# Gathered token rows in four quarters, turned on VectorE: a cross-attention and mixture-of-experts layer on one core

## The chip, the cores and the metric

The program runs on one core of a Trainium2 chip. The metric is the device time of one execution in microseconds (us); lower is better. Three runs of the kernel before gave 7022.52, 7029.73 and 7030.64 us, so the median is 7029.73. All arithmetic that ends in an output is fp32, with products of matrices done in parts on TensorE.

## The reference

`x` is 4 x 1024 tokens of width H = 1024. Two blocks are added to it, one after the other. The output has the shape of `x`.

```python
x = x + xattn(layernorm(x), ctx)        # ctx is (4, 1024, 1024)
x = x + ffn(layernorm(x), ...)

def xattn(x, weight):
    xq = quant_dequant_act_1x128(x)      # fp8 rounding, a scale per 128 columns of a row
    wq = quant_dequant_weight_128x128(weight)
    return einsum('emk,enk->emn', xq, wq)

def ffn(x, ...):                         # T = 4096 tokens, E = 32 experts, top K = 8, I = 512
    scores = sigmoid(x @ router_w)
    # 8 groups of 4 experts; the sum of the two best scores (+ bias) ranks the groups,
    # 4 groups are masked, and the 8 best experts of the rest are taken
    tkw = 2.5 * chosen_scores / chosen_scores.sum()
    routed = sum over the 8 chosen e of tkw[e] * (silu(x @ w_gate[e]) * (x @ w_up[e])) @ w_down[e]
    shared = (silu(x @ sw_gate) * (x @ sw_up)) @ sw_down      # inner width 1024
    return routed + shared
```

## The kernel before, in words

**First part (to about 960 us).** 32 tiles of 128 tokens go through layer norm, quantisation, the product with the context and the router's logits. The normed rows are stored to a table `tokens` in HBM, and x after attention to `out`. The loop is `phase_a`, and each engine has its own step function in it. The change touches nothing inside it.

**Second part (from about 960 us).** All expert work is one series of tiles of 128 slots. Each slot holds a token's number and a weight, in the HBM table `slots`, in which slot s of tile t stands at row s * LT + t. The shared expert is cut into two sets of inner width 512 (`SH` = 2), so the first 64 tiles are the 32 token tiles, twice, with weight 1. Then come the tiles of the 32 routed experts, each expert padded to whole tiles; their number is only known on the chip. Every tile does the same:

1. GpSimd loads the tile's 128 slots into `idx_g` (`load_idx`, L390) and again into `idx_s`, which has the weights and the addresses for the output.
2. GpSimd gathers 128 rows of `tokens`, 4 KB each, by one indirect DMA (`gather`, L393) into one of two buffers, `row_in_t[0]` and `row_in_t[1]`. Partition s gets the row of slot s.
3. TensorE transposes the 128 x 1024 block in eight matmuls with the identity into two PSUM banks (`gathered`, L1082, which calls `transposes`, L1020).
4. ScalarE copies the banks to `xT_hi`, rounded to the type that TensorE takes in one pass (`gathered_hi`, L571). VectorE subtracts that from the banks and gets the rest, `xT_lo` (`gathered_lo`, L789).
5. TensorE does the gate product and the up product, 8 blocks of three 128x512 matmuls each: high by high, high by low, low by high (`products`, L1025 to L1027). The weights are in such parts too.
6. ScalarE makes SiLU of the gate bank (L598), VectorE multiplies it with the up bank into `hid` (L804), TensorE transposes `hid` (four, L1130), and ScalarE and VectorE split it into `hT_hi` (L613) and `hT_lo` (L812).
7. The down product (24 matmuls) of a tile runs one tile later, behind the up product and the transposes of the next gathered rows. ScalarE scales its banks by the slot weights into `row_out` (L585), and GpSimd adds them to `out` by an indirect DMA with an add (`scatter`, L422).

TensorE's order in tile t is thus: gate(t), up(t), transposes of the rows of t+1, down(t-1), transposes of hid(t). When a set of weights ends, its three matrices are split again: ScalarE makes `w_hi` (L491) and VectorE `w_lo` (L672) from `w_raw`, four parts of 128x1024 for each matrix. SP loads `w_raw` (2 MB for each matrix, one DMA) as soon as the former contents are split.

**The order is written out by hand for each engine**, with semaphores. GpSimd's step for tile t (`tile_step`, L397) is: wait for the indices of t+2 and for the transposes of t (`s_xT`), gather t+2, wait until gather t+1 has landed, load the indices of t+3, wait for `row_out` of t-1 (`s_y`), scatter it, wait until that scatter has landed, load `idx_s` for t+1.

**Routing runs beside the tiles.** VectorE works out the choice of experts and the slot of each choice between its duties for tiles 0 to 21 (`scores_1` to `tables`); the longest pieces are four calls of `numbered` (L946 to L949). Then GpSimd copies 8 rows of numbers for each of 32 token tiles (L459, L460) and writes them to `slots` by eight indirect DMAs each (L464), one token tile ahead of each of its steps for tiles 22 to 53. This is called the slot stage here.

## Time and profile before

| | us |
|---|---|
| median of three runs | 7029.73 |
| profiled execution | 7032.61 |
| its span, first to last instruction | 7031.1 |
| TensorE matmuls busy | 6519.9 |
| TensorE weight loads busy (beside the matmuls) | 5419.1 |
| VectorE busy | 2122.5 |
| ScalarE busy | 1952.2 |
| GpSimd busy | 1879.5 |

A busy time is the union of an engine's instructions. The matmuls are pipelined, one starting before the one ahead has left, so what a matmul costs is read from the distance between starts, not from its duration. A DMA is shown twice: by the time that its issue takes on the engine, and by the time from issue to landing. "Idle before" names what an engine waited for, and costs nothing where the engine is not the one that sets the end.

### The profile page before, as it was taken

Reading aid. Unit: us, or ns where it says so; the run is one execution under the profiler, and the core shown is the slowest. Engines: PE = TensorE matmul, PEld = TensorE weight load, DVE = VectorE, ACT = ScalarE, POOL = GpSimd, SP = SyncE. Lnnn points to the kernel's source line nnn. Section 1 sums busy time; section 2 is a strip of 40 time slices with the busy share of each in tenths; the row PEclk is TensorE's granted clock in tenths of the full one; section 3 lists DMA queues with packets and bytes.
Section 4 is the critical chain, followed back from the end, with each engine's and each line's share of the span. In section 5 each row is a group of like instructions: output and inputs, shape, how many; then the busy total and the mean of one; then the engine's idle time right before and its main releaser. Section 6 shows DMA issues by size and latency. Waiting matters only on the chain.

```text
span 7031.1 us, 101076 instructions
## 1 busy us (share of the span) xinstructions
PE 6519.9 (93%) x30883; PEld 5419.1 (77%) x30885; DVE 2122.5 (30%) x3479; ACT 1952.2 (28%) x3474; POOL 1879.5 (27%) x1907
## 2 busy tenths in 40 slices
PE   0666799988989999999999999999999999999998
PEld 0555678777778888888888888888888888888887
DVE  2777863511112221223222222132222323233121
ACT  2344432112112222223222223232232323233221
POOL 1433322255542222222222222222222222222221
PEclk9877899999999999999999999999999999999999
DMA  1122242223223343434333334343444435344232
GB/s 57 71 73 72 78 138 60 51 52 86 48 58 95 83 96 72 96 96 131 96 96 94 94 96 116 75 120 87 114 109 105 131 81 158 96 131 131 60 60 54
DMA packets 235017, 635.56 MB, mean 90 GB/s; under 512 B 45454, under 2 KB 45456, under 8 KB 234960
## 3 DMA queue, kind: packets, MB, share of 16 engines
q0 software_dynamic: 135888, 387.30, 25.7%
q1 hardware_dynamic: 99072, 247.62, 10.3%
q8 instruction: 20, 0.33, 0.0%
q14 instruction: 37, 0.30, 0.0%
HBM read 424.46 MB, written 210.34 MB: 90 GB/s over the span
## 4 chain that ended last, share of the span: by engine, by line
PE 78%; issue 8%; POOL 5%; DVE 4%; DMA 3%; ACT 1%; POOLq 0%; DVEq 0%; ACTq 0%
PE bank L1025 24%; PE bank L1027 24%; PE bank L1026 24%; PE bank L1020 4%; POOL slots L464 3%; DMA out_dram<-row_out,idx_s 3%; PE bank L1130 2%; ACT w_hi L499 1%; DVE w_raw L661 1%; DVE w_lo L679 1%; POOL w_raw L365 0%; POOL scr L394 0%; PE bank L1049 0%; DVE w_raw L747 0%; DVE amax L742 0%
## 5 line engine op out<-in xcount | busy, mean ns | idle before, releaser
L1025 PE MATMUL bank<-w_hi,xT_hi 128*128 128x512 f32 x5856 | 2343.2, 400 | 152.4 <-DVE xT_lo L765 143.1
L1027 PE MATMUL bank<-w_hi,xT_lo 128*128 128x512 f32 x5856 | 2302.4, 393 | 0.0
L1026 PE MATMUL bank<-w_lo,xT_hi 128*128 128x512 f32 x5856 | 2299.1, 393 | 0.0
L1025 PEld LDWEIGHTS bank<-w_hi,xT_hi 128*128 128x128 f32 x5856 | 1113.8, 190 | 381.5 <-DVE xT_lo L765 98.0
L1027 PEld LDWEIGHTS bank<-w_hi,xT_lo 128*128 128x128 f32 x5856 | 1111.7, 190 | 239.6
L1026 PEld LDWEIGHTS bank<-w_lo,xT_hi 128*128 128x128 f32 x5856 | 1115.3, 190 | 220.8
L422 POOL DMA_INDIRECT out_dram<-row_out,idx_s x334 | 543.5, 1627 | 2276.4 <-ACT row_out L585 2190.6
L1025 PE MATMUL bank<-w_hi,hT_hi 128*128 128x512 f32 x2672 | 1077.0, 403 | 5.9 <-issue 5.9
L1026 PE MATMUL bank<-w_lo,hT_hi 128*128 128x512 f32 x2672 | 1047.7, 392 | 0.0
L1027 PE MATMUL bank<-w_hi,hT_lo 128*128 128x512 f32 x2672 | 1047.5, 392 | 0.0
L804 DVE TENSOR_TENSOR hid<-bank,silu 128x512 f32<-128x512 f32 x334 | 230.5, 690 | 2559.8 <-PE bank L1027 2559.7
L571 ACT ACTIVATE xT_hi<-bank 128x512 fp32r<-128x512 f32 x670 | 365.8, 596 | 1735.8 <-PE bank L1020 1735.8
L585 ACT ACTIVATE row_out<-bank,idx_s 128x512 f32<-128x512 f32 x668 | 459.8, 688 | 1277.3 <-PE bank L1027 1277.3
L391 POOL DMA_DIRECT2D idx_s<-slots x336 | 195.9, 583 | 1905.3 <-DMA out_dram<-row_out,idx_s 1857.4
L812 DVE TENSOR_TENSOR hT_lo<-bank,hT_hi 128x512 fp32r<-128x512 f32 x334 | 230.4, 690 | 1406.2 <-ACT hT_hi L613 1406.2
L598 ACT ACTIVATE silu<-bank 128x512 f32<-128x512 f32 x334 | 199.8, 598 | 1461.5 <-PE bank L1027 1461.5
L672 DVE TENSOR_TENSOR w_lo<-w_raw,w_hi 128x1024 fp32r<-128x1024 f32 x408 | 472.7, 1219 | 382.1 <-ACT w_hi L491 382.1
L1027 PEld LDWEIGHTS bank<-w_hi,hT_lo 128*128 128x128 f32 x2672 | 505.3, 189 | 106.9
L1025 PEld LDWEIGHTS bank<-w_hi,hT_hi 128*128 128x128 f32 x2672 | 507.6, 190 | 100.7 <-issue 6.2
L1026 PEld LDWEIGHTS bank<-w_lo,hT_hi 128*128 128x128 f32 x2672 | 507.7, 190 | 94.1
L1020 PE MATMUL bank<-ident,scr 128*128 128x128 f32 x2936 | 399.3, 281 | 172.6 <-ACT scr L522 90.9
L1020 PEld LDWEIGHTS bank<-ident,scr 128*128 128x128 f32 x2936 | 350.5, 144 | 230.5 <-DMA scr<-tokens,idx_g 91.4
(174 smaller groups left out, 3999.6 us busy)
## 6 DMA issues: line engine op xcount, KB each, us to landing
w_raw<-in_L_ffn_w_gate_dram SPq DMA_DIRECT2D x32, 2048.0 KB, 9.6
w_raw<-in_L_ffn_w_up_dram SPq DMA_DIRECT2D x32, 2048.0 KB, 12.0
w_raw<-in_L_ffn_w_down_dram SPq DMA_DIRECT2D x32, 2048.0 KB, 7.9
tokens<-scr POOLq DMA_DIRECT2D x33, 512.0 KB, 4.2
w_raw<-in_ctx_dram SPq DMA_DIRECT2D x32, 512.0 KB, 4.4
w_raw<-in_x_dram SPq DMA_DIRECT2D x32, 512.0 KB, 3.5
out_dram<-row_out POOLq DMA_DIRECT2D x32, 512.0 KB, 2.9
idx_g<-slots POOLq DMA_DIRECT2D x337, 1.0 KB, 3.5
```

Of the source, the lines that this page charges most:

```text
L422: pool.indirect_dma_start(out=out[:, :], out_offset=bass.IndirectOffsetOnAxis(ap=idx_s[m][:, 0:1].bitcast(U32), axis=0), in_=row_out_t[m], ...
L464: pool.indirect_dma_start(out=slots[:, :], out_offset=bass.IndirectOffsetOnAxis(ap=stage_rows[:, k:k + 1].bitcast(U32), axis=0), in_=stage ...
L571: act.activation(xT_hi[:, 4 * c:4 * c + 4, :], v3(bank[c][:], 4, P), ACT.Copy).then_inc(s_xhi, 1)
L585: act.activation(row_out_t[m][:, c * 512:(c + 1) * 512], bank[6 + c][:], ACT.Copy, scale=idx_s[m][:, 1:2].bitcast(F32)).then_inc(s_y, 1)
L598: act.activation(silu[:], bank[2][:], ACT.Silu).then_inc(s_silu, 1)
L672: v.tensor_tensor(w_lo[:, c, part], w_raw[:, c, part], w_hi[:, c, part].bitcast(F32), ALU.subtract).then_inc(s_wlo[c], 1)
L804: v.tensor_tensor(hid[:], bank[3][:], silu[:], ALU.mult).then_inc(s_h, 1)
L812: v.tensor_tensor(hT_lo[:], v3(bank[5][:], 4, P), hT_hi[:].bitcast(F32), ALU.subtract).then_inc(s_hlo, 1)
L1020: last = pe.transpose(dst[:, k * P:(k + 1) * P], src[:, (4 * c + k) * P:(4 * c + k + 1) * P], ident[:])
L1025: pe.matmul(dst, xs[0], ws[0], start=first, stop=False)
L1026: pe.matmul(dst, xs[0], ws[1], start=False, stop=False)
L1027: return pe.matmul(dst, xs[1], ws[0], start=False, stop=last)
```

## The change

Rows are no longer gathered whole. A gathered row is read as four quarters of 256 values, and each partition group of 32 gets one quarter: partition q * 32 + j holds quarter q of the rows of slots 4j to 4j+3, one beside another. Four indirect DMAs do that, each with its own column of indices; an index is 4 * token + q, worked out by GpSimd from the four slots in `idx_g` and the constant `quarter` (a partition's number shifted right by five). `idx_g` is loaded by a DMA whose source is the tile's 128 tokens broadcast to the four groups.

One VectorE instruction, `transpose`, turns all 32x32 blocks of the 128 x 1024 block and writes `row_tr`, from which ScalarE and VectorE then make `xT_hi` and `xT_lo`. The token axis comes out in the order r * 32 + j for slot 4j + r, and `idx_s` is loaded in the same order. The width axis comes out as q * 256 + k * 32 + i on partition q * 32 + i, so the gate and up weights are loaded in the same order, by four DMAs for each matrix. There is one row buffer instead of two. The gather of tile t+2 waits for VectorE's turn of tile t+1. VectorE's turn is the first thing in its step: in the step of tile t it turns the rows of t+1 and then makes hid(t).

GpSimd's step for tile t is now: wait for the indices of t+2 and for the turn of t+1, scale the indices, gather t+2 by four DMAs, load the indices of t+3, in the slot stage write one token tile's slots, check that the scatter of t-2 has landed, load `idx_s` for t, wait for `row_out` of t-1, scatter it. It no longer waits for the scatter that it has just issued.

```diff
+LOADS = (16 * QB, 16 * QB, 16)
-        row_in_t = [scr[:, 5 + n, :] for n in range(2)]
+        row_in = scr[:, 5, :]
+        row_tr = scr[:, 6, :]
...
+            def by_quarters(c, rows):
+                of = rows.rearrange("(q k i) n -> q i k n", q=QB, i=QP)
+                for q in range(QB):
+                    sp.dma_start(chunk(c, I)[q * QP:(q + 1) * QP], of[q]).then_inc(s_raw[c], 16)
...
-            slot_tiles = slots.rearrange("(p t) two -> p t two", p=P)
+            slot_tiles = slots.rearrange("(p t) two -> two t p", p=P)
+            slot_blocks = slots.rearrange("(j r t) two -> r j t two", r=QB, j=QP)
+            token_quarters = tokens.rearrange("t (q n) -> (t q) n", q=QB)
...
-            def gather(n):
-                pool.indirect_dma_start(out=row_in_t[n], out_offset=None, in_=tokens[:, :],
-                                        in_offset=bass.IndirectOffsetOnAxis(ap=idx_g[n][:, 0:1].bitcast(U32), axis=0)).then_inc(s_gath[n], 16)
+            def load_idx_g(n, t):
+                of = slot_tiles[0:1, bass.ds(t, 1), :].rearrange("one t p -> (one t p)")
+                with nc.allow_non_contiguous_dma(reason="four indices per partition"):
+                    pool.dma_start(idx_g[n][:], of.unsqueeze(0).to_broadcast([QB, P])).then_inc(s_idx_g[n], 16)
+
+            def gather(n, places):
+                pool.tensor_scalar(idx_q[n][:], idx_g[n][:], float(QB), quarter[:, 0:1], ALU.mult, ALU.add).then_inc(s_idx_q, 1)
+                pool.wait_ge(s_idx_q, places)
+                pool.sem_inc(s_passed)
+                for r in range(QB):
+                    pool.indirect_dma_start(out=row_in[:, r * QH:(r + 1) * QH], out_offset=None, in_=token_quarters,
+                                            in_offset=bass.IndirectOffsetOnAxis(ap=idx_q[n][:, r:r + 1].bitcast(U32), axis=0)).then_inc(s_gath[n], 16)
...
                 pool.wait_ge(s_idx_g[n], it * 16 + 32)
-                pool.wait_ge(s_xT, it * 4 + (2 * n + 2))
+                pool.wait_ge(s_tr, it * 2 + (n + 2))
                 pool.sem_inc(s_passed)
-                gather(n)
-
-                pool.wait_ge(s_gath[1 - n], it * 16 + (16 + 16 * n))
...
+                gather(n, it * 2 + (n + 3))
+                load_idx_g(1 - n, it * 2 + (n + 3))
+                if meanwhile is not None:
+                    meanwhile()
+                added(it, n)
+                if not isinstance(t, int) or t > 1:
+                    load_idx(idx_s[n], t, s_idx_s[n])
                 if not isinstance(t, int) or t > 0:
                     scatter(it, n)
...
             def scatter(it, n):
...
-                pool.wait_ge(s_add[m], it * 16 + 16 * n)
-                pool.sem_inc(s_passed)
-                load_idx(idx_s[m], it * 2 + (n + 1), s_idx_s[m])
...
+                for h in range(2):
+                    tile_step(i + first, h, lambda: place(h))
...
             def gathered_hi(k):
+                act.wait_ge(s_tr, k + 1)
                 for c in range(2):
-                    act.wait_ge(s_xT, k * 2 + (c + 1))
-                    act.activation(xT_hi[:, 4 * c:4 * c + 4, :], v3(bank[c][:], 4, P), ACT.Copy).then_inc(s_xhi, 1)
+                    act.activation(xT_hi[:, 4 * c:4 * c + 4, :], v3(row_tr[:, c * 512:(c + 1) * 512], 4, P), ACT.Copy).then_inc(s_xhi, 1)
...
+                act.wait_ge(s_up, t + 1)
                 gathered_hi(t + 1)
...
+            def turned(n, rows):
+                v.wait_ge(s_gath[n], rows)
+                v.transpose(row_tr.rearrange("p (k r j) -> p r k j", k=KB, r=QB), row_in.rearrange("p (r k i) -> p r k i", r=QB, k=KB)).then_inc(s_tr, 1)
...
             def tile(it, n):
                 t = it * 2 + n
                 early = isinstance(t, int)
+                v.wait_ge(s_xlo, t * 2 + 2)
+                v.sem_inc(s_passed)
+                turned((n + 1) % 2, it * 64 + (64 + (n + 1) // 2 * 64))
...
-            def gathered(n, k, rows):
-
-                pe.wait_ge(s_gath[n], rows)
-                for c in range(2):
-                    transposes(bank[c], row_in_t[n], c, s_xT)
...
-                gathered(1 - n, t + 1, it * 16 + (16 + 16 * n))
                 if not first or n > 0:
                     down(t - 1, set_was)
```

## Rows read from the trace of the kernel before

**Rows 1.** The page, part 4: the chain that ended last, share of the span by line.

```profile
PE bank L1025 24%; PE bank L1027 24%; PE bank L1026 24%; PE bank L1020 4%; POOL slots L464 3%; DMA out_dram<-row_out,idx_s 3%; PE bank L1130 2%; ACT w_hi L499 1%; DVE w_raw L661 1%; DVE w_lo L679 1%; POOL w_raw L365 0%; POOL scr L394 0%; PE bank L1049 0%; DVE w_raw L747 0%; DVE amax L742 0%
```

**Rows 2.** Busy time by stage: stretch, length, busy by engine, clock, DMA share, GB/s.

```profile
985.00:1380.00 395.00, 386.47 (x1821) 320.58 (x1821) 192.54 (x374) 79.02 (x132) 78.49 (x82) 0.99 0.29 66
...
2070.00:7018.00 4948.00, 4939.98 (x23456) 4115.58 (x23454) 1179.26 (x1501) 1352.16 (x2060) 1081.48 (x1118) 1.00 0.41 99
```

**Rows 3.** Waits of TensorE, 1400 to 2057 us: total us, times, longest.

```profile
PE bank L1020 <- DMA scr<-tokens,idx_g: 75.0, 31, 9.1
```

**Rows 4.** Timeline, 4000 to 4042 us: start, duration, engine, line, operation.

```profile
4001.62 0.60 ACT L598 ACTIVATE silu<-bank 128x512 f32<-128x512 f32 x1 [4.73 <-PE bank L1027]
...
4006.87 1.03 PE L1020 MATMUL bank<-ident,scr 128*128 128x128 f32 x8
...
4007.66 0.48 PE L1025 MATMUL bank<-w_hi,hT_hi 128*128 128x512 f32 x1
...
4007.97 0.40 PE L1026 MATMUL bank<-w_lo,hT_hi 128*128 128x512 f32 x1
...
4019.30 0.60 ACT L598 ACTIVATE silu<-bank 128x512 f32<-128x512 f32 x1 [4.73 <-PE bank L1027]
```

**Rows 5.** The same timeline, VectorE; in brackets idle time before, and its end's cause.

```profile
4007.14 0.69 DVE L804 TENSOR_TENSOR hid<-bank,silu 128x512 f32<-128x512 f32 x1 [9.52 <-PE bank L1027]
```

**Rows 6.** Timeline of GpSimd, one step of the slot stage.

```profile
1633.81 0.59 POOL L391 DMA_DIRECT2D idx_s<-slots  x1 [5.21 <-DMA out_dram<-row_out,idx_s]
...
1634.53 0.20 POOL L460 COPY stage_picks<-scr 128x16 int32 x1
1635.56 1.00 POOL L464 DMA_INDIRECT slots<-stage_picks,stage_rows  x1 [0.82 <-POOL stage_picks L460]
...
1645.80 1.00 POOL L394 DMA_INDIRECT scr<-tokens,idx_g  x1 [0.30 <-issue]
1646.77 0.62 POOL L391 DMA_DIRECT2D idx_g<-slots  x1
1647.70 1.63 POOL L422 DMA_INDIRECT out_dram<-row_out,idx_s  x1 [0.30 <-issue]
1654.28 0.59 POOL L391 DMA_DIRECT2D idx_s<-slots  x1 [4.95 <-DMA out_dram<-row_out,idx_s]
```

**Rows 7.** Timeline, slot stage, GpSimd and VectorE at the same time.

```profile
1615.86 1.58 POOL L464 DMA_INDIRECT slots<-stage_picks,stage_rows  x1 [0.31 <-issue]
1617.75 1.96 POOL L464 DMA_INDIRECT slots<-stage_picks,stage_rows  x1 [0.30 <-issue]
...
1615.39 4.63 DVE L672 TENSOR_TENSOR w_lo<-w_raw,w_hi 128x1024 fp32r<-128x1024 f32 x4 [5.67 <-ACT w_hi L491]
```

**Rows 8.** DMA issues of the whole span: count, KB each, median us to landing.

```profile
idx_g<-slots POOLq DMA_DIRECT2D x337, 1.0 KB, 3.5
...
scr<-tokens,idx_g POOLq DMA_INDIRECT x336, 4.3
...
tile_sets<-set_i POOLq DMA_DIRECT2D x2, 1.5 KB, 8.2
```

**Rows 9.** Line L452, the issue of tile_sets: duration in ns, min/median/max.

```profile
L452 POOL DMA_DIRECT2D tile_sets<-set_i x2: 779/792/805, 1388.8 to 1389.6; - x2
```

**Rows 10.** Timeline of VectorE around one piece of numbered.

```profile
1344.38 0.69 DVE L812 TENSOR_TENSOR hT_lo<-bank,hT_hi 128x512 fp32r<-128x512 f32 x1 [3.41 <-ACT hT_hi L613]
...
1356.75 0.69 DVE L804 TENSOR_TENSOR hid<-bank,silu 128x512 f32<-128x512 f32 x1
```

**Rows 11.** The chain of waits in order of time: start, us, what.

```profile
963.02 7.58 DMA idx_g<-slots
```

**Rows 12.** Timeline of GpSimd: the slot stage's first and last gather, of 32.

```profile
1410.34 1.00 POOL L394 DMA_INDIRECT scr<-tokens,idx_g  x1 [0.30 <-issue]
...
2057.83 1.00 POOL L394 DMA_INDIRECT scr<-tokens,idx_g  x1 [0.30 <-issue]
```

**Rows 13.** Timeline of GpSimd, its last row.

```profile
7025.48 0.57 POOL L391 DMA_DIRECT2D idx_s<-slots  x1 [5.25 <-DMA out_dram<-row_out,idx_s]
```

More of the change, by code:

```diff
@@ L36 @@
 PARTS = 4
+QB = 4
+QP = P // QB
+QH = H // QB
+LOADS = (16 * QB, 16 * QB, 16)
 CP = CH // PARTS
@@ L111, in xattn_moe_program @@
         stage_picks = sb("stage_picks", [P, 2 * TOPK], I32)
-        idx_g = [sb(f"idx_g{n}", [P, 2], I32) for n in range(2)]
+        idx_g = [sb(f"idx_g{n}", [P, QB], I32) for n in range(2)]
+        idx_q = [sb(f"idx_q{n}", [P, QB], I32) for n in range(2)]
+        quarter = sb("quarter", [P, 1])
+        quarter_i = sb("quarter_i", [P, 1], I32)
         idx_s = [sb(f"idx_s{n}", [P, 2], I32) for n in range(2)]
@@ L175, in xattn_moe_program @@
         s_add = [sem("s_add0"), sem("s_add1")]
-        s_xT = sem("s_xT")
+        s_idx_q = sem("s_idx_q")
+        s_quarter = sem("s_quarter")
+        s_tr = sem("s_tr")
         s_xhi = sem("s_xhi")
@@ L315, in _ @@
                     rows = src.rearrange("e k n -> (e k) n")[bass.ds(e * src.shape[1], src.shape[1]), :]
-                    sp.dma_start(chunk(c, src.shape[2]), rows.rearrange("(k p) n -> p k n", p=P)).then_inc(s_raw[c], 16)
+                    if c < 2:
+                        by_quarters(c, rows)
+                    else:
+                        sp.dma_start(chunk(c, H), rows.rearrange("(k p) n -> p k n", p=P)).then_inc(s_raw[c], 16)
         @block.gpsimd
@@ L387, in _ @@
             phase_a(pool, pool_step)
-            slot_tiles = slots.rearrange("(p t) two -> p t two", p=P)
+            slot_tiles = slots.rearrange("(p t) two -> two t p", p=P)
+            slot_blocks = slots.rearrange("(j r t) two -> r j t two", r=QB, j=QP)
+            token_quarters = tokens.rearrange("t (q n) -> (t q) n", q=QB)
             def load_idx(dst, t, done):
-                pool.dma_start(dst[:], slot_tiles[:, bass.ds(t, 1), :].rearrange("p t two -> p (t two)")).then_inc(done, 16)
@@ L411, in tile_step, with added @@
                 if not isinstance(t, int) or t > 0:
                     scatter(it, n)
+            def added(it, n):
+                after(pool, s_add[n], it * 16)
+                pool.sem_inc(s_passed)
             def scatter(it, n):
@@ L416, in scatter @@
                 pool.wait_ge(s_y, it * 4 + 2 * n)
-                if n == 0:
-                    after(pool, s_add[0], it * 16)
-                else:
-                    after(pool, s_add[1], it * 16)
                 pool.sem_inc(s_passed)
@@ L423, in scatter @@
                                         in_=row_out_t[m], in_offset=None, compute_op=ALU.add).then_inc(s_add[m], 16)
-                pool.wait_ge(s_add[m], it * 16 + 16 * n)
-                pool.sem_inc(s_passed)
-                load_idx(idx_s[m], it * 2 + (n + 1), s_idx_s[m])
             for n in range(2):
-                load_idx(idx_g[n], n, s_idx_g[n])
+                load_idx_g(n, n)
                 load_idx(idx_s[n], n, s_idx_s[n])
+            pool.wait_ge(s_clo, 2 * KB * B)
+            pool.wait_ge(s_norm_st, 16 * TT)
+            pool.wait_ge(s_idx_g[0], 16)
+            pool.wait_ge(s_quarter, 2)
+            gather(0, 1)
+            load_idx_g(0, 2)
             for n in range(2):
                 pool.wait_ge(s_x1_st[n], 16 * (TT // 2))
-            pool.wait_ge(s_norm_st, 16 * TT)
-            for n in range(2):
-                pool.wait_ge(s_idx_g[n], 16)
-                gather(n)
-            pool.wait_ge(s_gath[0], 16)
-            load_idx(idx_g[0], 2, s_idx_g[0])
+            pool.wait_ge(s_idx_g[1], 16)
+            pool.wait_ge(s_tr, 1)
+            gather(1, 2)
             first = ROUTE_STEPS // 2 + 1
@@ L456, in _, with place @@
             with pool.Fori(0, TT // 2) as i:
-                for h in range(2):
+                def place(h):
                     after(pool, s_slot_st, i * (32 * TOPK) + h * (16 * TOPK))
@@ L475, in _ @@
                         tile_step(it, n)
+            added(pairs, 0)
             scatter(pairs, 0)
-            for s, more in ((s_add[0], 0), (s_add[1], 0), (s_idx_g[0], 32), (s_idx_g[1], 16), (s_idx_s[0], 16), (s_idx_s[1], 16), (s_gath[0], 16), (s_gath[1], 16)):
-                pool.wait_ge(s, pairs * 16 + more)
+            for s, more in ((s_add[0], 0), (s_add[1], 0), (s_idx_g[0], 32), (s_idx_g[1], 16), (s_idx_s[0], 0), (s_idx_s[1], 0), (s_gath[0], 64), (s_gath[1], 64)):
+                pool.wait_ge(s, pairs * (64 if more == 64 else 16) + more)
                 pool.sem_inc(s_passed)
@@ L485, in root, with split_hi @@
                 act.activation(sd[k][:], sm[k][:, 0:1], ACT.Sqrt).then_inc(s_sqrt[k], 1)
-            def split_hi(c, loaded, parts=range(PARTS)):
-                act.wait_ge(s_raw[c], loaded)
+            def split_hi(c, set_no, parts=range(PARTS)):
+                act.wait_ge(s_raw[c], set_no * LOADS[c] + LOADS[c])
                 for s in parts:
@@ L788, in gathered_lo @@
                     v.wait_ge(s_xhi, k * 2 + (c + 1))
-                    v.tensor_tensor(xT_lo[:, 4 * c:4 * c + 4, :], v3(bank[c][:], 4, P),
+                    v.tensor_tensor(xT_lo[:, 4 * c:4 * c + 4, :], v3(row_tr[:, c * 512:(c + 1) * 512], 4, P),
                                     xT_hi[:, 4 * c:4 * c + 4, :].bitcast(F32), ALU.subtract).then_inc(s_xlo, 1)
```

27 lines of the change are left out of this document (12 added, 15 removed).

## The prediction

> **What bounds the kernel now.** I read the chain of waits first. The three matmul lines L1025 to L1027 hold 24% of it each and TensorE's transposes at L1020 4%; GpSimd's slot writes (L464) and the scatter's landing have 3% each, everything else less [rows 1]. The table by stage then says where. Between 2070 and 7018 us TensorE is busy 4939.98 of 4948 us at a granted clock of 1.00; between 985 and 1380 us 386.47 of 395 [rows 2]. In both, time leaves only if an instruction leaves TensorE. The stage between, where GpSimd writes the slot table, differs: its list of waits has 31 waits of TensorE's transposes for gathered rows, 75.0 us [rows 3]. There the DMA-issuing work of GpSimd sets the pace.
>
> One tile of the steady stage: from SiLU to SiLU 17.68 us (4019.30 - 4001.62). The eight transposes start at 4006.87, the first matmul of the down product at 4007.66, the second at 4007.97 [rows 4]. The tile's 72 matmuls otherwise start every 0.228 us: 17.68 - 1.10, less about 0.4 for the four transposes of hid, over 71.
>
> **TensorE's part.** Eight transposes and the slow start of the matmul behind them take 4007.97 - 4006.87 = 1.10 us; without them one matmul stands there, 0.23. Gain 0.87 us per tile, period 16.81. Bounds: 0.79 (to the next start only) and 1.03 (the busy time of the eight). There are 334 tiles (336 gathers [rows 8], two of them ahead of the end): 22 before the slot stage, 32 in it (256 slot writes, 8 each), 280 after.
>
> **Does something else come last in a steady tile?** Put up(t)'s end at U; hid (L804) starts at U+0.1. The row of L804 [rows 5] has 9.52 us idle before it, so in a 17.68 us period DVE had ended hT_lo 8.15 after the last hid, that is at U+8.3, and at U+7.4 without the transposes. The new order on DVE: transpose of tile t+2, then hid(t+1) at U+16.9. Behind the DVE transpose thus wait hid, xT_lo and all that PE does with them. The trace has no DVE transpose. Nearest row: the 128x1024 subtraction, 4.63 us for four, 1.16 each [rows 7]; I take 1.3. Ends: 0.69, a 512-column operation [rows 5], and 4.63, as if it were four passes. Even the upper end fits into the 9.5 us of cover, and into the 4.9 left when four split parts (4.63) stand there. Behind it xT_lo has a lead of its own: two halves of 0.69 behind hid, with ScalarE's copies beside them, end at about U+2.6, and PE needs it at U+5.9 (24 matmuls of the down product, 5.5, and 0.4). Cost on the path: nothing.
>
> Reading SBUF instead of PSUM (L571, L789): same sizes, no change taken.
>
> GpSimd: the single row buffer allows the next gather only after the transpose, U+8.8. It then issues the scale (0.2 and the 0.83 us wait that the trace has between the last staging copy at 1634.53 and the first slot write at 1635.56: 1.03), and four gathers. An indirect DMA costs the same for 8-byte slots as for 4 KB rows (0.97 and 1.00) and they follow at 1.28 (eight in 1645.80 - 1635.56) [rows 6], so 3 x 1.28 + 0.97 = 4.81. Landing: 4.3 from issue now [rows 8], so 3.3 after the last one. Rows are there at U+17.9; DVE wants them at U+24.2 (the next U+7.4). Cover 6.3 us. The index load (issued at about U+14.6) is wanted at U+25.6: cover 11.0. Scatter: no path.
>
> Index load: 512 four-byte values with a broadcast instead of 128 pairs. Landing now 3.5 us for 128 pairs; the nearest row with single four-byte values, tile_sets with 384, takes 8.2 [rows 8]. By count that is 18 ns for each value beyond 128, hence 3.5 + 384 x 0.018 = 10.5 as one end, 3.5 as the other; tile_sets writes HBM, this one reads it as the 3.5 does, so I take 6, under the 11.0. Cost nothing, but this cover is the thinnest.
>
> Weight loads in quarters: SP issues 4 for 1. A raw buffer is loaded as soon as its split is done and is wanted when the set ends. All of the steady stage's idle time on TensorE is 8 us [rows 2], so today's loads cost next to nothing; SP has no other work. I take nothing; what they add in traffic is part of rival B.
>
> Steady gain: 278 tiles x 0.87 = 241.9 us (the first two tiles behind the slot stage still follow GpSimd).
>
> **Before the slot stage.** 22 x 0.87 = 19.1. DVE's longest routing pieces run here: from hT_lo's end at 1345.07 to hid at 1356.75 without idle, 11.7 us [rows 10]. With 1.3 more: U+7.4+11.7+1.3 = U+20.4, hid done at U+21.1 and xT_lo at U+22.5, where PE wants it at U+16.8+5.9 = U+22.7. Just covered; with the upper end of the transpose the four such tiles lose some 3 us each. Start of the stage: the first index load lands after 7.58 us [rows 11]. New: about 2 more for the index load, 1.0 scale, 3.8 for three more gathers, 1.3 transpose, less some 1 of PE transposes: 7 later (3 to 20). Net gain 12.
>
> **The slot stage.** GpSimd's tile now: 11.1 for staging and eight slot writes, 1.28 gather, 0.92 index load and gap, 1.63 scatter, then 5 waiting for it to land [rows 6]. First and last gather: 2057.83 - 1410.34 over 31 steps = 20.89 each [rows 12]. New, without the wait: 1.03 + 4.81 + 0.85 (index load; 0.62 for 128, 0.79 for 384 [rows 6, 9]) + 11.10 (1634.40 to the last write's end) + 0.59 (idx_s) + 0.30 + 1.63 = 20.3. The trace has the price of DVE beside it: two slot writes took 1.58 and 1.96 instead of 0.97 while DVE subtracted SBUF from SBUF for 4.63 us [rows 7], 1.6 us in 4.63. The xT_lo subtraction (1.3 us) now has two SBUF inputs too: 0.45 a tile. The stage's splits are worth 0.4 a tile today (20.89 against the undisturbed 1654.28 - 1633.81 = 20.47) [rows 6, 12]. That makes 21.1. The first gather of the stage now stands ahead of the slot writes, 11 us earlier, at about 1400 in this timeline; 32 x 21.1 = 675 later, at 2075, comes the gather of the first tile behind the stage, and its gate product after 1.03 + 4.81 + 3.3 + 1.3 + 2.6 = 13 more: 2088. Today that product stands at 2057.83 + 11.1 (4.3 landing, 0.87, 5.5 and 0.4 on TensorE) + 17.7 = 2086.6. Loss 2. The removed wait of 5 pays for three gathers, no more. Ends of the step: 20.3 and 23.3 (rival A).
>
> Here the Trainium skill, "SBUF — State Buffer", section "Who interferes with whom", says that a DVE instruction with two SBUF inputs contends with a GpSimd instruction that reads SBUF, and that a `tensor_tensor` should leave descriptor generation alone (which it calls inferred). This trace agrees with the first half, and its 1.58 and 1.96 us speak against taking the second for all indirect DMAs. By the second half alone the step would be 20.65 and the total 14 us lower.
>
> **End.** The last scatter is no longer followed by a 0.57 us index load with its landing: it starts at 7025.48 [rows 13], the span ends at 7031.1. Gain 5.5.
>
> **Sum**, against the profiled execution (7032.6 around a span of 7031.1): 7032.6 - 12 + 2 - 241.9 - 5.5 = 6775. The runs' median, 7029.7, lies 2.9 below: 6772.
>
> **Rivals.**
> A. GpSimd pays by the value: the index load costs four times 0.62, 2.5 instead of 0.85, and the split subtractions hit four gathers too: step 23.3, +2.2 x 32 = +70: 6842. For it: 0.62 to 0.79 as values triple. Against: that slope gives 0.85. Chance 0.14.
> B. The single buffer uncovers landings. TensorE's longest wait for a gather was 9.1 us, its mean 75.0 / 31 = 2.4 [rows 3], so a disturbed landing came some 6.7 late; with four DMAs in place of one, for rows and weights, half again, 10. That is 4 over the 6.3 of cover, once per set of 32: +124: 6896. Against: TensorE idles 8 us in the whole steady stage. Chance 0.09.
> C, the slow side. The index load becomes the pace. Its place: the load is issued behind the gathers and the next gather waits for it. It decides from a landing of 11.0 us on (1.03 + 4.81 + landing = 16.8); at 11.9 all of the 0.87 is lost, and each further microsecond costs about 300. By engine instead of by count: tile_sets is 24 values on each of 16 DMA engines (8.2 us), index pairs 8 (3.5): 0.29 us a value. Spread over sixteen engines the new load is 32 values, 3.5 + 24 x 0.29 = 10.5; over four it is 128: 38 us, a period of 44 and some 15,800 us in all. At a moderate 15 us: period 20.8, 6775 + 4 x 300 = 7975. Against: the 8.2 us are writes to HBM. Chance 0.06.
> The Trainium skill, "DMA: Bandwidth & Descriptors", section "Rules for kernel authors", says that an outermost zero-stride broadcast of c copies confines a DMA to at most c engines, and that single elements each take a descriptor. The new load's source is such a broadcast of four; no run shows it yet.
> D. The change doesn't bring what it says: TensorE only waits for xT_lo where it transposed, 7030. Against: xT_lo's lead of 3.3 us. Chance 0.03.
>
> **Numbers.** My forecast 0.68: 6772. The four rivals have 0.32. Faster by over 0.2% (14 us; less can't be told from no change here): forecast, A and B, 0.91; within: 0.03; slower: 0.06. Range: below, 0.1 more per tile from the transposes (1.03 end: -48) is unlikely in full, a step of 20.3 is -26: 6730. Above, A and half of B: 6860.
>
> **What would show it.** Right: steady SiLU-to-SiLU 16.8, no L1020 from gathered rows, DVE transposes near 1.3 us starting right behind hT_lo, GpSimd's slot step near 21 with no wait for the scatter's landing. Wrong: TensorE idle before L1025 for xT_lo in the steady stage (B, C); in C GpSimd's scale sits idle for "DMA idx_g". The forecast is wrong above all if the index load lands later than 11 us, or if the indirect DMAs of 1 KB rows cost other than 1.28 each.

## The result, and the profile after

The changed kernel takes 6804.19 us (median of four runs, 6797.96 to 6806.41) where the kernel before, on the same chip, takes 7030.00 (7022.52 to 7030.64): a ratio of 0.968, 95% interval 0.9664 to 0.9695. The forecast was 6772 in a range of 6730 to 6860. So the direction and the mechanism held, and 32 us of gain are missing.

The profiled execution took 6797.96 us around a span of 6796.4. Where did the time go? One instruction a tile, the SiLU (L598 before, L636 now), cuts both spans into the same pieces. Each piece is the difference of two starts in the timeline:

| piece | before | after | difference | forecast |
|---|---|---|---|---|
| start to the first SiLU | 987.73 | 992.65 | +4.9 | +7 |
| tiles 0 to 22 | 396.71 | 379.55 | -17.2 | -19.1 |
| tiles 22 to 56, slot stage | 707.74 | 733.58 | +25.8 | +2 |
| tiles 56 to 333, steady | 4897.36 | 4653.58 | -243.8 | -241.9 |
| last SiLU to the end | 41.56 | 37.04 | -4.5 | -5.5 |
| sum | | | -234.7 | -257.5 |

The profiled execution is thus 23 us above the sum of the forecast's steps (6775), almost all of it in the slot stage. The other 9 lie in which execution was profiled: this one was 6.2 below its median, that of before 2.9 above. In the six versions below that have the quarters and whose start is as here or nearly so, the first SiLU comes at 994.0 to 995.7 us and tiles 0 to 22 take 381.4 to 383.7; here it is 992.65 and 379.55, so the first two pieces of this execution are together 5 to 7 us better than there.

Part of that difference is TensorE's clock. TensorE now idles 20.21 us before its first gate matmul, where it idled 3.67 and 1.49 before. The granted clock from 985 to 1040 us was 1.00 before, 0.95 in this execution, and 0.88 to 0.91 in those others; in one of them (the version with half the slot writes) matmuls of the first tile start 0.43 us apart instead of 0.23, and the tile takes 19.09 us instead of 15.38. The forecast had no term for this.

**Steady stage.** The table by stage of the kernel after (columns as in [rows 2]) answers to [rows 2]:

```profile
985.00:1380.00 395.00, 383.87 (x1710) 315.55 (x1711) 228.04 (x405) 86.65 (x141) 198.21 (x178) 0.98 0.40 70
1400.00:2057.00 657.00, 565.79 (x2290) 450.79 (x2289) 128.70 (x162) 116.44 (x192) 501.52 (x539) 0.91 0.34 58
2130.00:6790.00 4660.00, 4649.12 (x21020) 3848.03 (x21018) 1491.37 (x1766) 1358.42 (x2045) 2287.11 (x2210) 1.00 0.55 105
```

TensorE is still busy for all but 11 us from 2130 to 6790 us; only its list is shorter. In the middle stage it is busy for 566 of 657 us. One steady tile in the timeline, to be held against [rows 4, 5], without the weight loads:

```profile
6725.76 0.60 ACT L636 ACTIVATE silu<-bank 128x512 f32<-128x512 f32 x1 [4.73 <-PE bank L1078]
...
6730.77 0.39 PE L1078 MATMUL bank<-w_hi,xT_lo 128*128 128x512 f32 x1
...
6731.00 0.39 PE L1076 MATMUL bank<-w_hi,hT_hi 128*128 128x512 f32 x1
...
6731.27 0.69 DVE L854 TENSOR_TENSOR hid<-bank,silu 128x512 f32<-128x512 f32 x1 [8.37 <-PE bank L1078]
6731.94 1.29 DVE L836 TENSOR_TENSOR xT_lo<-scr,xT_hi 128x512 fp32r<-128x512 f32 x2
6737.85 0.69 DVE L862 TENSOR_TENSOR hT_lo<-bank,hT_hi 128x512 fp32r<-128x512 f32 x1 [4.62 <-ACT hT_hi L651]
6738.72 1.25 DVE L831 STREAM_TRANSPOSE scr<-scr 128x1024 f32<-128x1024 f32 x1 [0.18 <-issue]
...
6742.57 0.60 ACT L636 ACTIVATE silu<-bank 128x512 f32<-128x512 f32 x1 [4.75 <-PE bank L1078]
```

Between the last matmul of the up product (6730.77) and the first of the down product (6731.00) lies one ordinary distance, 0.23. Before, the eight transposes and the slow start behind them put 1.10 us there for one such distance. SiLU to SiLU is 16.81 (6742.57 - 6725.76). The turn, 1.25 us, stands right behind hT_lo, and 8.37 us of idle time are left on VectorE before the next hid.

**Slot stage.** GpSimd's timeline over one step, from scatter to scatter, against [rows 6]:

```profile
1711.75 1.67 POOL L457 DMA_INDIRECT out_dram<-row_out,idx_s  x1 [0.30 <-issue]
1713.51 0.26 POOL L424 TENSOR_SCALAR idx_q<-idx_g,quarter 128x4 int32<-128x4 int32 x1
1714.64 1.05 POOL L428 DMA_INDIRECT scr<-tokens,idx_q  x1 [0.87 <-POOL idx_q L424]
1716.00 0.97 POOL L428 DMA_INDIRECT scr<-tokens,idx_q  x1 [0.30 <-issue]
1717.27 0.95 POOL L428 DMA_INDIRECT scr<-tokens,idx_q  x1 [0.30 <-issue]
1718.52 0.94 POOL L428 DMA_INDIRECT scr<-tokens,idx_q  x1 [0.30 <-issue]
1719.46 1.65 POOL L420 DMA_DIRECT2D idx_g<-slots  x1
1721.12 0.20 POOL L494 COPY stage_rows<-scr 128x8 int32 x1
...
1722.32 1.07 POOL L499 DMA_INDIRECT slots<-stage_picks,stage_rows  x1 [0.87 <-POOL stage_picks L495]
...
1732.25 0.77 POOL L414 DMA_DIRECT2D idx_s<-slots  x1
1733.31 1.66 POOL L457 DMA_INDIRECT out_dram<-row_out,idx_s  x1 [0.30 <-issue]
```

No wait for a landing is left, nor one for TensorE's results: from 1402 to 2082 us GpSimd waits for no other engine. Every microsecond of the step is its own work, and TensorE's lower clock in this stage (0.91) doesn't set its pace. By starts: scatter 1.76, scale and its wait 1.13, four gathers 4.82, index load 1.66, staging and eight slot writes 11.13, idx_s and its gap 1.06: 21.56. The forecast had, in this order, 1.63, 1.03, 4.81, 0.85, 11.10 and 0.89: 20.3. The first and the last scatter of the stage stand 31 steps apart, 680.53 / 31 = 21.95 each, where 21.1 was forecast:

```profile
1401.54 1.66 POOL L457 DMA_INDIRECT out_dram<-row_out,idx_s  x1 [0.30 <-issue]
...
2082.07 1.66 POOL L457 DMA_INDIRECT out_dram<-row_out,idx_s  x1 [0.30 <-issue]
```

**DMAs.** The issues of the whole span, against [rows 8] (count, KB each, median us from issue to landing), then the single line of the index load with its shortest, median and longest issue in ns and landing in us:

```profile
scr<-tokens,idx_q POOLq DMA_INDIRECT x1344, 2.9
...
idx_g<-slots POOLq DMA_DIRECT2D x337, 2.0 KB, 4.6
```

```profile
L420 POOL DMA_DIRECT2D idx_g<-slots x337: 1572/1647/1662, 954.8 to 6762.8; - x169
...
DMA to landing us min/median/max: 4.5/4.6/11.6
```

The index load lands in 4.6 us in the median (6 was taken), far from the 11 from which rival C decides. Its issue, 1.65 us, is what the forecast had at 0.85.

### The profile page after: what moved, and what is told of

Same layout as the page of the kernel before. It is cut to its first block, busy times and chain, and to the rows that moved or that the text cites. A ratio compares the mean times of both kernels' runs of the same rounds, so it can differ in the third digit from the quotient of the medians.

```text
span 6796.4 us, 98197 instructions
## 1 busy us (share of the span) xinstructions
PE 6257.6 (92%) x28203; PEld 5158.9 (76%) x28205; DVE 2511.6 (37%) x3816; ACT 1966.6 (29%) x3474; POOL 3384.5 (50%) x3249
## 4 chain that ended last, share of the span: by engine, by line
PE 75%; POOL 8%; issue 8%; DVE 6%; ACT 1%; DMA 1%; POOLq 0%; DVEq 0%; ACTq 0%
PE bank L1076 24%; PE bank L1078 24%; PE bank L1077 24%; POOL slots L499 3%; POOL scr L428 2%; PE bank L1172 2%; DVE w_raw L699 1%; POOL out_dram L457 1%; POOL idx_g L420 1%; ACT w_hi L537 1%; DVE w_lo L717 1%; POOL w_raw L385 0%; POOL idx_s L414 0%; DVE w_raw L785 0%; DVE amax L780 0%
## 5 line engine op out<-in xcount | busy, mean ns | idle before, releaser
L1076 PE MATMUL bank<-w_hi,xT_hi 128*128 128x512 f32 x5856 | 2367.8, 404 | 218.8 <-DVE xT_lo L803 155.4
L428 POOL DMA_INDIRECT scr<-tokens,idx_q x1344 | 1330.7, 990 | 599.9 <-issue 298.7
L457 POOL DMA_INDIRECT out_dram<-row_out,idx_s x334 | 579.0, 1733 | 1620.1 <-ACT row_out L623 1603.3
L1077 PEld LDWEIGHTS bank<-w_lo,xT_hi 128*128 128x128 f32 x5856 | 1128.9, 193 | 226.2
L1076 PE MATMUL bank<-w_hi,hT_hi 128*128 128x512 f32 x2672 | 1041.6, 390 | 8.7 <-issue 6.0
L609 ACT ACTIVATE xT_hi<-scr 128x512 fp32r<-128x512 f32 x670 | 386.7, 624 | 1552.7 <-PE bank L1078 1341.8
L636 ACT ACTIVATE silu<-bank 128x512 f32<-128x512 f32 x334 | 199.8, 598 | 1396.8 <-PE bank L1078 1324.4
L420 POOL DMA_DIRECT2D idx_g<-slots x337 | 554.9, 1647 | 0.5
L831 DVE STREAM_TRANSPOSE scr<-scr 128x1024 f32<-128x1024 f32 x335 | 415.3, 1240 | 239.7 <-DMA scr<-tokens,idx_q 216.1
```

What stands on the lines that cost most here:

```text
L420: pool.dma_start(idx_g[n][:], of.unsqueeze(0).to_broadcast([QB, P])).then_inc(s_idx_g[n], 16)
L428: pool.indirect_dma_start(out=row_in[:, r * QH:(r + 1) * QH], out_offset=None, in_=token_quarters, in_offset=bass.IndirectOffsetOnAxis(ap= ...
L457: pool.indirect_dma_start(out=out[:, :], out_offset=bass.IndirectOffsetOnAxis(ap=idx_s[m][:, 0:1].bitcast(U32), axis=0), in_=row_out_t[m], ...
L609: act.activation(xT_hi[:, 4 * c:4 * c + 4, :], v3(row_tr[:, c * 512:(c + 1) * 512], 4, P), ACT.Copy).then_inc(s_xhi, 1)
L831: v.transpose(row_tr.rearrange("p (k r j) -> p r k j", k=KB, r=QB), row_in.rearrange("p (r k i) -> p r k i", r=QB, k=KB)).then_inc(s_tr, 1)
L1076: pe.matmul(dst, xs[0], ws[0], start=first, stop=False)
```

## The experiments

Each was timed in three rounds, beside the kernel before on the same chip. Unless said otherwise it starts from the kernel after.

### The order alone

This one starts from the kernel before: its gathers and TensorE's transposes stay, GpSimd gets the new order. `meanwhile` is the slot writes, `added` the check of the scatter of t-2. The wait for the landing of gather t+1 stays.

```diff
                     load_idx(idx_g[0], it * 2 + 4, s_idx_g[0])
+                if meanwhile is not None:
+                    meanwhile()
+                added(it, n)
+                if not isinstance(t, int) or t > 1:
+                    load_idx(idx_s[n], t, s_idx_s[n])
                 if not isinstance(t, int) or t > 0:
                     scatter(it, n)
...
-                pool.wait_ge(s_add[m], it * 16 + 16 * n)
-                pool.sem_inc(s_passed)
-                load_idx(idx_s[m], it * 2 + (n + 1), s_idx_s[m])
...
-                for h in range(2):
+                def place(h):
...
+                for h in range(2):
+                    tile_step(i + first, h, lambda: place(h))
```

> GpSimd's loop in the new order, with the rows still gathered whole and transposed on TensorE. Theory 1 (in the slot stage GpSimd's issues add up to the pace, and only there the order matters): a step is 11.1 us of staging and slot writes, 1.3 gather, 0.6 index load, 1.1 idx_s with its gap, 1.7 scatter = 15.8, below TensorE's 17.68. So the stage runs at 17.68 per tile instead of 20.9, some 100 us less: 6930 us. The steady stage stays at 17.68. Theory 2 (the stage waits for DMA landings and traffic that the order does not change): 7020 to 7030.

6922.82 us (6920.28 to 6923.78), ratio 0.9847 (0.9831 to 0.9864). Tiles 22 to 54 take 565.76 us instead of 669.30: 17.68 each, TensorE's own pace. Of GpSimd's step 2.50 us are now idle:

```profile
1727.91 0.58 POOL L391 DMA_DIRECT2D idx_s<-slots  x1
1730.99 1.61 POOL L427 DMA_INDIRECT out_dram<-row_out,idx_s  x1 [2.50 <-ACT row_out L590]
1732.91 1.00 POOL L394 DMA_INDIRECT scr<-tokens,idx_g  x1 [0.30 <-issue]
```

The reordering is worth 108 us by itself. It takes the 5 us of landing out of each step; 3.2 us of them count (103.5 / 32), since TensorE becomes the pace.

### The quarters alone

Four quarters and VectorE's turn, with GpSimd's order as before (the edit above, the other way round).

> Quarters and VectorE transpose, with GpSimd's loop in the old order (slot writes ahead of the gather, and a wait for each scatter's landing before idx_s is loaded). Theory 1: the slot step grows from 21.6 by the 5 us landing to 26.6, 32 times: +155, so about 6960 us; the steady stage stays at 16.80, since the landing's wait ends some 1.5 us before VectorE would miss its rows. Theory 2 (the order brings nothing, the whole gain is TensorE's): 6804. A third outcome, the steady stage above 16.80, would show that the single row buffer needs the new order everywhere: each 0.1 us there is 28 us.

7165.64 us (7156.61 to 7170.90), ratio 1.019 (1.0173 to 1.0207): slower than before, and a miss of 206 us. The slot stage did about what was expected: tiles 22 to 54 take 860.50 us, 167 more than in the kernel after (155 expected), with most steps from 25 to 27.6 us. The steady stage did not: tiles 56 to 333 take 4846.7 us, 193 more than in the kernel after. Most tiles still go at 16.80; some 39 take 18 to 28 us. In this stage VectorE waits for gathered rows: here is the list of waits, 2400 to 6500 us (total us, times, longest), and GpSimd's timeline around one such tile:

```profile
DVE scr L830 <- DMA scr<-tokens,idx_q: 1020.4, 232, 11.1
POOL idx_s L414 <- DMA out_dram<-row_out,idx_s: 955.8, 155, 10.1
```

```profile
3760.60 1.66 POOL L453 DMA_INDIRECT out_dram<-row_out,idx_s  x1 [0.31 <-issue]
3772.37 0.76 POOL L414 DMA_DIRECT2D idx_s<-slots  x1 [10.10 <-DMA out_dram<-row_out,idx_s]
3773.22 0.26 POOL L424 TENSOR_SCALAR idx_q<-idx_g,quarter 128x4 int32<-128x4 int32 x1
3774.33 1.70 POOL L428 DMA_INDIRECT scr<-tokens,idx_q  x1 [0.85 <-POOL idx_q L424]
3776.33 1.88 POOL L428 DMA_INDIRECT scr<-tokens,idx_q  x1 [0.30 <-issue]
```

A scatter whose landing keeps GpSimd waiting for 10.1 us, instead of the 5.3 to 5.7 of the steps around it, holds back the gather that is queued behind it, and with one row buffer that gather has no tile in reserve. I had costed the wait in the slot stage alone. In the kernel after, VectorE waits 3.4 us for gathered rows between 2130 and 6790 us, in one tile:

```profile
DVE scr L831 <- DMA scr<-tokens,idx_q: 3.4, 1, 3.4
```

The loss is not all waiting. Between 2400 and 6500 us the tiles take some 181 us more than 16.80 each, and TensorE idles 112 us; behind the waits it also runs at a lower clock. In the step shown it idles 2.15 and 0.96 us around the transposes of hid, and from 3794.3 to 3796.5 the granted clock is 0.50, the lower of its two levels (1.2 and 2.4 GHz), and 1.00 again from 3797.5 on. From 2400 to 6500 us 208 matmuls start 0.40 to 0.45 us apart instead of 0.23, some 42 us more; the kernel after has none such from 2400 to 4000 us.

What the runs show is that the quarters and the old wait lose this time together: the old wait with whole rows and two buffers costs the steady stage nothing (4897.36 before, 4897.35 with the order alone), nor do the quarters without it. The quarters bring both the single buffer and a longer series of issues (four gathers, the index load), and no run has them with two buffers. That the missing buffer is what counts is argued. The two halves of the change move the time by -108 and +135 (against 7030.91, the median of before in those rounds), and together by -226 (against 7030.00): they cannot be added.

### Half the slot writes

Four instead of eight slot writes per token tile; the output then leaves out four of the eight chosen experts.

```diff
-                    for k in range(TOPK):
+                    for k in range(TOPK // 2):
...
```

> The changed kernel with only the first four of each token's eight slot writes (the other four choices are left out of the output; the number of tiles stays). Theory 1: the slot step falls from 21.6 by 4 x 1.27 to 16.5, below TensorE's 16.80, so the stage runs at 16.8 per tile: -155 us, about 6650. Theory 2 (the stage is paced by the chain gather, landing, VectorE's turn, next gather, not by the sum of issues): it stays at about 21, 6790 to 6804.

6646.50 us (6643.84 to 6650.59). Tiles 22 to 54 take 543.96 us, 17.0 each. In the kernel after, tiles 22 to 56 take 733.58 us, 162 more than at TensorE's pace (34 x 16.80); with four issues out of GpSimd's step they take 577.56, and 156 of the 162 are gone.

### A slot table in the order of the tiles

Slot s of tile t stands at row t * 128 + s. A group's four slots are then one run of 32 bytes, token and weight, and the index load has 128 runs, 4 KB in all, instead of 512 single values (2 KB). The first contents of the table, the loads of `idx_s` and the rows that the slot writes go to follow the new order too.

```diff
-                of = slot_tiles[0:1, bass.ds(t, 1), :].rearrange("one t p -> (one t p)")
...
-                    pool.dma_start(idx_g[n][:], of.unsqueeze(0).to_broadcast([QB, P])).then_inc(s_idx_g[n], 16)
+                of = slots[bass.ds(t * P, P), :].rearrange("p two -> (p two)")
+                pool.dma_start(idx_g[n][:], of.unsqueeze(0).to_broadcast([QB, 2 * P])).then_inc(s_idx_g[n], 16)
```

> The changed kernel with the slot table in the order of the tiles, so that the four slots of a partition are one run of 32 bytes: the index load has 128 runs instead of 512 single values, with the same broadcast to four groups. Theory 1 (the 1.65 us issue is paid by the value): it falls to about 0.7, the slot step to 20.6: -31 us, and the first index load lands some 4 us sooner: about 6770 us. Theory 2 (the broadcast over four groups costs it, not the number of runs): it stays at 1.65, and the time at 6804.

6780.97 us (6777.46 to 6783.68), ratio to before 0.9648 (0.9632 to 0.9664). The load's row in GpSimd's timeline, and the scatters around it:

```profile
1704.74 1.67 POOL L460 DMA_INDIRECT out_dram<-row_out,idx_s  x1 [0.30 <-issue]
...
1712.47 0.77 POOL L423 DMA_DIRECT2D idx_g<-slots  x1
...
1725.81 1.66 POOL L460 DMA_INDIRECT out_dram<-row_out,idx_s  x1 [0.30 <-issue]
```

Issue 0.77 instead of 1.65, though twice the bytes are loaded with the same broadcast; the issues of `idx_s`, the gathers and the scatter are as in the kernel after. Tiles 22 to 54 take 672.27 us instead of 693.87, and 22 to 56 706.92 instead of 733.58, so the 24 us that the forecast missed in the slot stage come back (706.92 against 707.74 before). The theory had 6770, 11 less than measured. One part: the first index load was to land 4 us sooner and lands 1.5 sooner, 10.00 us in the chain instead of 11.53.

### Whole rows where GpSimd sets the pace

Tiles 32 to 63 are gathered whole by one indirect DMA and transposed on TensorE, as before; all others by quarters.

```diff
+            def gather_whole(n):
+                pool.indirect_dma_start(out=row_in, out_offset=None, in_=tokens[:, :],
+                                        in_offset=bass.IndirectOffsetOnAxis(ap=idx_g[n][:, 0:1].bitcast(U32), axis=0)).then_inc(s_gathw, 16)
...
+                if whole:
+                    gather_whole(n)
+                    pool.sem_inc(s_idx_q)
+                else:
+                    gather(n, it * 2 + (n + 3 - skipped))
```

> The changed kernel, but the tiles 32 to 63 (the second set of the shared expert, whose slots hold plain token numbers) gather their rows whole by one indirect DMA and transpose them on TensorE; their gate and up weights lie in natural order. Where GpSimd sets the pace (slot stage, 21.57 us a clean step, about 21.8 in the mean) this takes scale, wait and three gathers (0.26 + 0.87 + 3 x 1.28 = 5.0) and 0.9 to 1.0 of the index load out of the step. Theory 1 (in the slot stage GpSimd's issue work alone is the pace): its step becomes about 15.8, under TensorE's 17.68, so the 24 tiles of the stage that lie in the second set go at 17.68: 24 x 4.1 = 98 less; the 8 others of the set go from 16.80 to 17.68: 7 more. Total near 6804 - 91 = 6713, range 6700 to 6735. Theory 2 (the slot stage is held back by something else, landings or the slot writes beside DVE): the step stays near 21 and the time near 6811.

6711.27 us (6707.33 to 6714.57), ratio 0.9550 (0.9534 to 0.9566), 2 us below theory 1's 6713. Tiles 22 to 54 take 600.46 us (-93.4), tiles 56 to 64 140.57 (+6.2), the rest of the steady stage 4519.18, exactly as in the kernel after. GpSimd now waits for TensorE there:

```profile
1700.33 1.64 POOL L469 DMA_INDIRECT out_dram<-row_out,idx_s  x1 [0.30 <-issue]
1704.06 1.02 POOL L436 DMA_INDIRECT scr<-tokens,idx_g  x1 [2.09 <-PE bank L1207]
1705.08 0.79 POOL L433 DMA_DIRECT2D idx_g<-slots  x1
```

### The same with the table in the order of the tiles

Both edits together.

> The same, with the slot table in the order of the tiles, so that an index load reads one run per four slots. Theory 1: only the 8 or so steps of the slot stage that still gather by quarters gain, by 0.87 each, 7 us, and the start some 1 to 2 us more: 6702 to 6706. Theory 2 (the row-major table's gain of 23 us in the changed kernel came from shorter landings or less traffic rather than from GpSimd's issue): the gain over the version above is again near 20: 6690.

6706.57 us (6705.45 to 6707.95), ratio 0.9545 (0.9529 to 0.9561). It is 4.7 us less than the version above, where theory 1 had 8 to 9 (6702 to 6706), and far from the 20 of theory 2: tiles 22 to 54 take 594.56 us (-5.9), tiles 64 to 333 again 4519.18. The table helps where GpSimd is the pace, and only there. This is the fastest version that leaves nothing out.

### The index load twice

```diff
-                    pool.dma_start(idx_g[n][:], of.unsqueeze(0).to_broadcast([QB, P])).then_inc(s_idx_g[n], 16)
+                    for dst in (idx_g[n], idx_spare[n]):
+                        pool.dma_start(dst[:], of.unsqueeze(0).to_broadcast([QB, P])).then_inc(s_idx_g[n], 16)
```

> The changed kernel with each of GpSimd's broadcast index loads issued twice, the second into a spare buffer. Theory 1 (this load costs 1.65 us of issue where GpSimd is the pace, and nothing elsewhere): slot stage + 34 x 1.65 = 56, start + 3.3 to 5, steady stage at 16.80 per tile as before; total 6804 + 60 = 6864, range 6855 to 6875. Theory 2 (the load matters by its landing or its traffic, for example because it lies on few DMA engines): landings get longer than 5 us and the steady stage has uncovered tiles, so the time rises by more than 80, to 6885 or above. Theory 3 (GpSimd's step in the slot stage has slack): near 6810.

6865.55 us (6863.87 to 6869.73), 61 more. Tiles 22 to 54 take 749.43 us (+55.6, 1.74 for each of 32 steps; forecast 56 for 34 of 1.65), tiles 64 to 333 again 4519.18. The first SiLU comes at 1002.09, some 7 us later than in the other versions, where 3.3 to 5 was expected. Twice the single values cost nothing where TensorE sets the pace: theory 2, and with it rival C, is out by a wide margin.

### Four turns for one

```diff
-                v.transpose(...).then_inc(s_tr, 1)
+                for again in range(4):
+                    turn = v.transpose(...)
+                    if again < 3:
+                        turn.then_inc(s_again, 1)
+                        v.wait_ge(s_again, k * 3 + (again + 1))
                 turn.then_inc(s_tr, 1)
```

> The changed kernel with VectorE's transpose of the gathered rows done four times, 4 x 1.24 = 5.0 us instead of 1.24; this is the upper bound (4.63) that I had set for the unknown operation. Theory 1 (it lies in VectorE's idle time): steady tiles stay at 16.80; the tiles with the long routing pieces (some 4) lose up to 3.7 each, 15, the first tile 3.7, the slot stage nothing: total 6804 + 10 to 20 = 6814 to 6824. Theory 2 (the lead of the turn over what TensorE needs is shorter than 3.7 us where VectorE splits weights at the same time, 12 or 13 tiles of each set of 32, or where a gather lands late because it waits for the turn): more than 1 us in such tiles, 90 or more of them in the steady stage: 6900 or above.

6864.28 us (6862.87 to 6868.60), 60 more: neither theory. By pieces, against the kernel after: tiles 0 to 22 +27.8 (some 3 of them because the profiled execution of the kernel after was quick there), tiles 22 to 56 +12.2, tiles 56 to 333 +22.7. The steady stage nearly holds, 0.08 a tile, so most of the cover is there, as the forecast had it for its upper end. It breaks in three tiles by 4 to 6 us, elsewhere by less than 1.7. Ahead of one of the three, split parts stand before the turn (two groups of four, 4.63 and 4.62 us), and the next gather waits for it. VectorE and GpSimd there:

```profile
3229.10 4.63 DVE L711 TENSOR_TENSOR w_lo<-w_raw,w_hi 128x1024 fp32r<-128x1024 f32 x4 [1.84 <-ACT w_hi L530]
...
3235.45 4.62 DVE L711 TENSOR_TENSOR w_lo<-w_raw,w_hi 128x1024 fp32r<-128x1024 f32 x4
...
3240.59 5.41 DVE L833 STREAM_TRANSPOSE scr<-scr 128x1024 f32<-128x1024 f32 x4
...
3246.22 0.27 POOL L425 TENSOR_SCALAR idx_q<-idx_g,quarter 128x4 int32<-128x4 int32 x1 [4.54 <-DVE scr L833]
```

Such groups stand before a turn elsewhere too, as at 2270 to 2286 us, without a loss; what singles out the three tiles is open.

Beside the long routing pieces two tiles lose 6.6 and 6.2 us (24.21 and 23.76 instead of 17.57 and 17.61), where I expected up to 3.7 in some four: VectorE has no slack there. That the rest comes from the gather, late behind a late turn, is only argued. The first and the third tile lose 6.0 and 3.9 us.

### The slot writes ahead of the gather again

The wait for the scatter's landing stays out, the place of the slot writes goes back.

```diff
-                    tile_step(i + first, h, lambda: place(h))
+                    place(h)
+                    tile_step(i + first, h)
```

> The changed kernel with one half of GpSimd's reordering undone: in the slot stage the eight slot writes of a step stand ahead of its gather again, as before; the scatter's landing is still checked two tiles later, so that GpSimd doesn't wait for the scatter it has just issued. Theory 1 (what the quarters need is the removal of that wait; the place of the slot writes only shifts the gathers once): the same instructions per step, 21.6 to 21.8 us, steady stage at 16.80; the first gather of the stage starts 11 us later: total 6804 + 0 to 15, say 6812. Theory 2 (the gathers must stand ahead of the slot writes, since with a single row buffer their landing is uncovered otherwise): the step rises by the landing and the turn, 2 to 5 us, 34 x 2 to 5 = 70 to 170: 6870 or above. In the run with quarters and the old order (7165.64) the steady stage lost 5 to 6 us once or twice a set; by theory 1 none of that is here.

6810.16 us (6809.89 to 6813.34), ratio 0.9695 (0.9678 to 0.9712): 6 us more than the kernel after, tiles 22 to 54 in 703.33 us. Of GpSimd's new order it is the removed wait that counts; the place of the slot writes is worth one shift of the first gather.

## Why the prediction held, and what it missed

- **TensorE's 0.87 us a tile: right.** Measured 0.88 (243.8 / 277), as read from the distance between starts; the busy time of the eight would have given 1.03.
- **The turn on VectorE, 1.3 us, hidden: right.** 1.24 us (1231 to 1249 ns in 335), in its idle time; four turns in a row (5.41 us) cost the steady stage 0.08 us a tile. The tiles with the long routing pieces were called just covered; two of them take 17.6 instead of 16.8 us. That is 1.6 of the 1.9 us by which tiles 0 to 22 fall short.
- **Gathers at 1.28 each: right.** A DMA of 1 KB rows costs GpSimd what one of 4 KB rows does (0.96 us and the gap of 0.30). From issue to landing it takes 2.9 us in the median, where 4.3 was taken.
- **The slot stage: the direction right, the size wrong.** The mis-sized term is "+ 0.85 (index load; 0.62 for 128, 0.79 for 384)". It measured 1.65. The slope was taken from a DMA that stores 384 values, and I carried it to one that loads 512 single values with a broadcast. The double load (+1.74 a step) and the table in the order of the tiles (-0.88 on the load) show that the load's issue is paid nearly in full in this stage, so the term is worth about 0.81 x 32 = 26 us. The rest of the clean step: idx_s and the scatter with their gaps 2.82 instead of 2.52 (the issue of idx_s in the new order is 0.77, where 0.59 was taken), and the scale 1.13 instead of 1.03. Against that, collisions were costed too high: 0.8 a step in the forecast, 21.95 - 21.56 = 0.39 measured. A slot write beside the xT_lo subtraction takes 1.14 us in the mean (31 of them) instead of 0.96, so 0.18 a tile instead of 0.45. Here 1.25 too little and 0.4 too much give 0.85: two errors of opposite sign, so the step came out closer than its terms, by luck.
- **Rival A** was half right: the index load does cost more than the slope gave (2.5 us by four times the price of 128; measured 1.65), but the collisions with gathers that it added hardly came: in the slot stage 3 of 124 gathers met a split. **Rival B** describes what the quarters did with the old order, late rows behind a disturbed DMA, and 193 us lost in the steady stage; in the change nothing is lost there. **Rival C** is out (4.6 us of landing, and 55.6 us for twice the values: 1.74 a step, of which 1.58 is the second issue). **Rival D** is out: TensorE is busy for 4649 of 4660 steady microseconds.
- **The start** cost more than the 7 taken. The last store of the normed rows went out 8.2 us earlier in this execution (954.32 instead of 962.50, in code that the change doesn't touch), and the first SiLU stands 4.9 later: 13.1, within the 3 to 20. In two of the versions above, in the same code, they go out at 957.39 and 957.88 (half the slot writes, and slot writes first). The chain shows 11.53 us for the first index load instead of 7.58 [rows 11], 3.95 more where about 2 was taken, and 8.80 from the issue of the last of the four gathers to its landing, where the forecast took nothing more for it than before (4.10 in that chain):

```profile
954.84 11.53 DMA idx_g<-slots
...
971.84 8.80 DMA scr<-tokens,idx_q
...
980.67 1.26 DVE scr L831
```

- **The end**: -4.5 for -5.5.

## What to carry to other kernels

An engine that issues DMAs has two prices, issue and landing, and which one counts differs by stage: the same index load cost 1.65 us a tile where GpSimd was the pace and nothing elsewhere, so the form of a data move may be chosen per stage (whole rows for 32 of 334 tiles gave 93 us more). When an edit lengthens an engine's list and another takes a wait out of it, cost each alone first: here one was slower than before by itself, with the wait standing ahead of a gather that had lost its second buffer. And look for the price of a DMA's issue in a row with the same count and kind of pieces and the same direction, not the same bytes. Last, a wait of TensorE can cost more than its length: behind the waits of the quarters alone, the matmuls ran at the lower clock for a while.

## What was not expected of the hardware

- The issue of a plain DMA on GpSimd depends on how the data is cut and not on the bytes: with the same broadcast it takes 1.65 us (alone) or 1.58 (as the second in a row) for 512 values of four bytes, and 0.77 for 128 runs of 32 bytes, which are twice the bytes. Landing: 4.6 us and 2.3. The count alone doesn't give the price either: 128 pairs took 0.58 to 0.62 us in the kernel before and 0.71 to 0.77 in the order in which the kernel after loads `idx_s`, and 384 single values, stored, took 0.79 [rows 9]. What makes the step from 0.79 to 1.65, the load instead of the store, the broadcast of single values or the count, is open.
- That load has a source broadcast over four groups. The Trainium skill, "DMA: Bandwidth & Descriptors", section "Rules for kernel authors", confines such a DMA to at most four engines. No view here shows the engines of one DMA; the 4.6 us, and the 2.3 for 4 KB with the same broadcast, are against a large price for it, at this size.
- An indirect DMA's issue is lengthened by a VectorE subtraction with two SBUF inputs in the slot stage of the kernel after: five slot writes beside the split of w_lo took 1.38 to 1.97 us, three gathers 1.05 to 1.95, against 0.96 alone. In the steady stage of the run with four turns, 31 scatters that met both the split and the turns behind it took 3.4 in the mean, against 1.72 beside the turns alone. This speaks against reading the section "Who interferes with whom" of the Trainium skill's page "SBUF — State Buffer" as if a `tensor_tensor` left all descriptor generation alone. But in the steady stage of the kernel after (2100 to 4100 us) 24 gathers beside the same split took 1.01 in the mean. What makes the difference is open.
